# A graph network on one core: 32 of 392 tiles of each pass by source picked by TensorE with one-hots instead of gathered

## The edit

In the three passes by source, 32 of the 98 groups (`PICKS`) lose their last gather. That tile is made on TensorE instead. VectorE multiplies the identity by the tile's 128 node numbers, and TensorE multiplies that by ones, so that every partition holds all 128 numbers in PSUM. ScalarE takes, for each of the 25 node tiles j, the absolute distance |number - (128 j + partition)| and then relu(1 - distance), five node tiles at a time, which is one where the node is the partition's and zero elsewhere. TensorE multiplies the 25 one-hots by the 25 tiles of AGG, summed in PSUM, and VectorE links the tile from there. There are two sets of one-hots and four PSUM banks for picked tiles. The one-hots lie in the space (YBASE) that held the turned tiles YT; these now lie in C, where the own term overwrites each after it has been read.

```diff
--- before.py
+++ after.py
@@ -1246,15 +1246,29 @@
         def nothing_beside(st, name):
             return {}
 
-        def edge_pass(name, index, ops, mask, weighted, beside=nothing_beside):
+        def edge_pass(name, index, ops, mask, weighted, beside=nothing_beside, picks=()):
 
             op0, op1 = ops
             U = 2 * SETS
+            pick_of = {g: i for i, g in enumerate(picks)}
+            CH, BITS = 5, NT // 5
+            hot_rows, diag, node_of, key = carve(YBASE, ((2, NT, P), F32), ((2, P), F32), ((NG,), F32), ((NT,), F32))
+            def dmas(g):
+                return sum(GT - (k in pick_of) for k in range(g % SETS, g + 1, SETS))
             with Stage(nc, name) as st:
                 got = gathered
                 stored = [st.sem(f"stored{b}") for b in range(OB)]
                 moved, linked = (st.sem(n) for n in ("moved", "linked"))
-                mv = st.stack.enter_context(nc.psum_tensor(f"{name}_mv", [P, 4, 2 * D], F32))
+                if weighted:
+                    mv = st.stack.enter_context(nc.psum_tensor(f"{name}_mv", [P, 4, 2 * D], F32))
+                if picks:
+                    keyed, laid, spread, apart, hots, used = (st.sem(n) for n in ("keyed", "laid", "spread", "apart", "hots", "used"))
+                    rows_ps = st.stack.enter_context(nc.psum_tensor(f"{name}_pr", [P, 2, 512], F32))
+                    made_ps = st.stack.enter_context(nc.psum_tensor(f"{name}_pm", [P, 4, 512], F32))
                 side = beside(st, name)
                 flat = side.get("flat", True)
 
@@ -1282,16 +1296,41 @@
                             eng.wait_ge(moved, 2 * (g - SETS + 1))
                         elif g >= SETS:
                             eng.wait_ge(linked, GT * (g - SETS + 1) + 8)
-                        for k in range(GT):
+                        for k in range(GT - (g in pick_of)):
                             t = g * GT + k
                             eng.indirect_dma_start(G[:, q * GT + k, 0:D], None, T,
                                                    bass.IndirectOffsetOnAxis(ap=index[:, t:t + 1], axis=0)).then_inc(got[q].sem, 16)
 
                 @block.tensor
                 def _(eng):
+                    def spread_nodes(i):
+                        if i < len(picks):
+                            eng.wait_ge(laid, i + 1)
+                            if i >= 2:
+                                eng.wait_ge(hots, (i - 1) * BITS)
+                            eng.matmul(rows_ps[:, i % 2, 0:P], ones[:, :], diag[:, i % 2, :], start=True, stop=True).then_inc(spread, 1)
+                    def pick(g, q, turn):
+                        if g not in pick_of:
+                            return
+                        i = pick_of[g]
+                        if i == 0:
+                            spread_nodes(0)
+                        spread_nodes(i + 1)
+                        if i >= 4:
+                            eng.wait_ge(linked, (picks[i - 4] + 1) * GT + 8)
+                        for c in range(BITS):
+                            eng.wait_ge(hots, i * BITS + c + 1)
+                            for j in range(c * CH, (c + 1) * CH):
+                                n = P if j < NT - 1 else LAST
+                                last = eng.matmul(made_ps[:, i % 4, 0:D], hot_rows[0:n, i % 2, j, :], AGG[0:n, j, :], start=j == 0, stop=j == NT - 1)
+                            last.then_inc(used, 1)
                     early, late = beside_on("tensor", eng)
-                    if early or late:
-                        pipelined(NG, U, eng, *early, *late, flat=flat)
+                    steps = [*early, *([(pick, 0)] if picks else []), *late]
+                    if steps:
+                        pipelined(NG, U, eng, *steps, flat=flat)
                     if "tensor_end" in side:
                         side["tensor_end"](eng)
 
@@ -1307,7 +1346,25 @@
                                                       scale=WE[:, ds(g * GT + (2 * h + k), 1)])
                             last.then_inc(moved, 1)
 
+                    def one_hots(g, q, turn):
+                        if g in pick_of:
+                            i = pick_of[g]
+                            if i == 0:
+                                eng.wait_ge(keyed, 2)
+                            eng.wait_ge(spread, i + 1)
+                            for c in range(BITS):
+                                if i >= 2:
+                                    eng.wait_ge(used, (i - 2) * BITS + c + 1)
+                                at = slice(c * CH, (c + 1) * CH)
+                                for j in range(c * CH, (c + 1) * CH):
+                                    last = eng.activation(hot_rows[:, i % 2, j, :], rows_ps[:, i % 2, 0:P], ACT.Abs, bias=key[:, j:j + 1])
+                                last.then_inc(apart, 1)
+                                eng.wait_ge(apart, i * BITS + c + 1)
+                                eng.activation(hot_rows[:, i % 2, at, :], hot_rows[:, i % 2, at, :], ACT.Relu, bias=1.0, scale=-1.0).then_inc(hots, 1)
                     early, late = beside_on("scalar", eng)
+                    early = [*early, *([(one_hots, 5)] if picks else [])]
                     steps = [*early, *([(move, 0)] if weighted else []), *late]
                     if steps:
                         pipelined(NG, U, eng, *steps, flat=flat)
@@ -1322,8 +1379,11 @@
                                 eng.wait_ge(stored[q % OB], turn * (U // OB * 16) + q // OB * 16)
                             if not weighted:
                                 if k == 0:
-                                    got[q % SETS].arrived(eng, turn * (U // SETS * GT) + (q // SETS * GT + GT))
+                                    got[q % SETS].arrived(eng, dmas(g))
                                 here = G[:, q % SETS * GT + k, 0:D]
+                                if k == GT - 1 and g in pick_of:
+                                    eng.wait_ge(used, (pick_of[g] + 1) * BITS)
+                                    here = made_ps[:, pick_of[g] % 4, 0:D]
                             else:
                                 if k % 2 == 0:
                                     eng.wait_ge(moved, g * 2 + (k // 2 + 1))
@@ -1335,15 +1395,27 @@
                             behind = O[:, q % OB, k - 1, :] if k else O[:, (q - 1) % OB, GT - 1, :]
                             eng.scalar_tensor_tensor(O[:, q % OB, k, :], behind, mask[:, ds(g * GT + k, 1)], here, op0, op1).then_inc(linked, 1)
 
+                    def lay_out(g, q, turn):
+                        if g in pick_of:
+                            i = pick_of[g]
+                            if i >= 2:
+                                eng.wait_ge(spread, i - 1)
+                            eng.tensor_scalar(diag[:, i % 2, :], ident[:, :], node_of[:, g:g + 1], None, ALU.mult).then_inc(laid, 1)
+                    if picks:
+                        eng.tensor_copy(node_of[:, :], index.rearrange("p (g k) -> p g k", k=GT)[:, :, GT - 1]).then_inc(keyed, 1)
+                        eng.tensor_scalar(key[:, :], iota_b[:, 0:NT], -float(P), iota_p[:, 0:1], ALU.mult, ALU.subtract).then_inc(keyed, 1)
+                        eng.wait_ge(keyed, 2)
+                    picking = [(lay_out, 7)] if picks else []
                     early, late = beside_on("vector", eng)
-                    pipelined(NG, U, eng, *early, (link, 0), *late, flat=flat, head=0 if flat else U)
+                    pipelined(NG, U, eng, *early, *picking, (link, 0), *late, flat=flat, head=0 if flat else U)
                     if "vector_end" in side:
                         side["vector_end"](eng)
             for q in range(SETS):
-                got[q].close(GT * ((NG - q + SETS - 1) // SETS))
-        YT = YBASE[:, 0:2 * NP].rearrange("p (k n) -> p k n", k=2)
+                got[q].close(dmas(NG - 1 - (NG - 1 - q) % SETS))
+        CT = C[:, :, 0:D].rearrange("p t (k n) -> p t k n", k=2)
         BNS, BMV, BF = sb("BNS", [P, 2, 7, 6]), sb("BMV", [P, 2, 2]), sb("BF", [P, 2, 2])
 
         def batch_norm(name, layer, gather, w1=None, table=None, out_rows=None):
@@ -1400,16 +1472,15 @@
                         if t + 2 < NT:
                             cross(t + 2)
                     for t in range(NT):
-                        nodes = slice(t * P, (t + 1) * P)
                         if t % u == 0:
                             eng.wait_ge(normed, (t // u + 1) * 2)
                         if t >= 4:
                             eng.wait_ge(moved, t - 3)
                         for k in range(2):
                             if w1 is not None:
-                                last = eng.matmul(ps[:, t % 4, 0:D], YT[:, k, nodes], w1[:, k, :], start=k == 0, stop=k == 1)
+                                last = eng.matmul(ps[:, t % 4, 0:D], CT[:, t, k, :], w1[:, k, :], start=k == 0, stop=k == 1)
                             else:
```

(18 more changed lines are left out.)

## The computation

```python
N, E, D = 3125, 50000, 256          # the shapes of src, dst and x here
for l in range(3):
    xi, xj = x[src], x[dst]
    e = relu((xj - xi) @ thetas[l].T + xi @ phis[l].T)
    agg = segment_max(e, src, num_segments=N)
    agg = where(agg < -1e30, 0.0, agg)
    mu, var = agg.mean(axis=0), agg.var(axis=0)
    x = relu((agg - mu) * rsqrt(var + 1e-5) * gammas[l] + betas[l])
```

## The kernel as it stood

| what | value |
|---|---|
| time, median of 3 | 5857.95 us (5855.79 to 5866.92) |
| profiled execution: its own time, its span | 5843.88 us, 5842.1 us |
| GpSimd busy over the span | 3366.3 us, 58% |
| VectorE busy | 3033.6 us, 52% |
| TensorE busy | 1608.4 us, 28% |
| ScalarE busy | 1018.7 us, 17% |
| DMA traffic over the span | 153 GB/s |

### Profiler output for the unedited kernel

The page is one execution under the profiler, slowest core; times in us unless marked ns, Lnnn a source line. Parts: engine busy times, 40 slices in busy tenths (PEclk is TensorE's granted clock), DMA queues, the critical chain, the costliest instruction groups (busy, mean ns, idle before and its releaser), DMA issues. The chain is left out here.

```text
span 5842.1 us, 34938 instructions
## 1 busy us (share of the span) xinstructions
PE 1608.4 (28%) x7148; PEld 1077.3 (18%) x7148; DVE 3033.6 (52%) x9035; ACT 1018.7 (17%) x2614; POOL 3366.3 (58%) x3435
## 2 busy tenths in 40 slices
PE   5111053444634446444452000130004200050003
PEld 4110042222422224311121000120003100040003
DVE  5577444444534445577776777663333333233333
ACT  3223323333223333200002111120001000010002
POOL 3566635556256553466655666327773777637772
PEclk8555575555755556766666555565556555575556
DMA  3545534545245452255534566326652565436552
GB/s 104 165 158 179 182 98 157 163 155 168 87 149 166 159 166 73 93 178 180 176 128 125 185 189 188 107 74 206 207 191 86 194 202 188 152 118 205 190 188 72
DMA packets 319655, 898.09 MB, mean 154 GB/s; under 512 B 75371, under 2 KB 111576, under 8 KB 319320
## 3 DMA queue, kind: packets, MB, share of 16 engines
q0 software_dynamic: 161760, 439.40, 27.1%
q1 hardware_dynamic: 157688, 456.53, 20.5%
HBM read 449.86 MB, written 445.80 MB: 153 GB/s over the span
## 5 line engine op out<-in xcount | busy, mean ns | idle before, releaser
L1287 POOL DMA_INDIRECT WORK<-table,SRCI x1568 | 1509.1, 962 | 1141.1 <-issue 502.9
L1287 POOL DMA_INDIRECT WORK<-table,BYSRC x1176 | 1200.4, 1021 | 659.0 <-issue 505.2
L1336 DVE SCALAR_TENSOR_TENSOR WORK<-WORK,LOWE 128x256 f32<-128x256 f32 x1564 | 759.7, 486 | 1112.4 <-DMA WORK<-table,BYSRC 374.2
L1336 DVE SCALAR_TENSOR_TENSOR WORK<-WORK,NST,e_mv 128x256 f32<-128x256 f32 x1173 | 562.6, 480 | 568.8 <-issue 384.6
L1306 ACT ACTIVATE e_mv<-WORK,WE 128x256 f32<-128x256 f32 x1176 | 485.8, 458 | 329.4 <-DVE WORK L1336 228.3
L1641 POOL DMA_INDIRECT WORK<-table_attention,SRCI x392 | 374.8, 956 | 196.0 <-issue 117.8
L990 PE MATMUL bn_ps<-ident,WORK 128*128 128x128 f32 x6 | 2.0, 433 | 1333.3 <-DVEq L148 531.9
L897 PE MATMUL e_rb<-ARENA 98*128 98x128 bf16 x392 | 114.7, 293 | 748.6 <-ACT ARENA L913 665.4
L961 PE MATMUL e_hi<-ARENA 128*128 128x392 bf16 x392 | 188.9, 482 | 345.7 <-remote 164.8
L899 PE MATMUL e_ra<-ARENA 98*128 98x32 f32 x784 | 249.0, 412 | 0.0
L990 PEld LDWEIGHTS bn_ps<-ident,WORK 128*128 128x128 f32 x6 | 0.9, 204 | 1335.1 <-issue 1335.1
(11 more groups left out here) (355 smaller groups left out, 4557.8 us busy)
## 6 DMA issues: line engine op xcount, KB each, us to landing
edge_results<-WORK SPq DMA_DIRECT2D x686, 512.0 KB
edge_results_attention<-WORK SPq DMA_DIRECT2D x98, 544.0 KB
WORK<-table,SRCI POOLq DMA_INDIRECT x1568
table<-ARENA SPq DMA_DIRECT2D x35, 640.0 KB, 3.2
WORK<-table,BYSRC POOLq DMA_INDIRECT x1176
WORK<-table_attention,SRCI POOLq DMA_INDIRECT x392
table_attention<-ARENA SPq DMA_DIRECT2D x5, 660.0 KB
X<-in_x SPq DMA_DIRECT2D x4, 640.0 KB
```

Source lines behind the costliest of these rows:

```text
L1287: eng.indirect_dma_start(G[:, q * GT + k, 0:D], None, T, bass.IndirectOffsetOnAxis(ap=index[:, t:t + 1], axis=0)).then_inc(got[q].sem, 16)
L1336: eng.scalar_tensor_tensor(O[:, q % OB, k, :], behind, mask[:, ds(g * GT + k, 1)], here, op0, op1).then_inc(linked, 1)
```

## A guess before measuring

GpSimd's gathers were taken to go on setting the pace of the three passes. From 5858 us, 127 us of gathers came off and 10 us were added for first picks at TensorE's lower clock: 5742 us, range 5715 to 5850.

## Measured

The kernel now needs 1.6% more time.

The kernel became slower: a median of 5953.82 us (5943.47 to 5981.26, 8 runs) against 5858.55 us before (5850.9 to 5869.62, 10 runs), a ratio of 1.0164 with a 95% interval of 1.0147 to 1.018. The forecast was 5742 us, range 5715 to 5850.

A forecast was written before the change was run, and what follows sets the result against it.

The forecast's parts named there:

- The gathers are the pace, one is worth 1.32 us.: In the three passes GpSimd's gathers set the end; 32 fewer save 42 us a pass, 127 us in all.
- A pick takes TensorE 11.6 us, which fits under the 14.9 us of the gathers.: In the passes, 25 products of 0.465 us make a picked tile in 11.6 us, within 14.9 us of gathers.
- ScalarE takes 11 to 14 us a pick, narrowly under.: In the passes, 25 distances and five long ones-minus take 11 to 14 us a picked tile, under 14.9 us.
- The strongest way to the other side is that TensorE is granted the full clock only half of the time: In the passes, TensorE waiting for ScalarE takes 17.4 us a pick; kernel near 6040 us, slower overall given 0.24.
- The turned tiles' move costs nothing.: Moving the turned tiles to the other buffer leaves sizes as they are and should cost nothing.

The follow-up runs named there:

- TensorE's loop: Against the changed kernel, TensorE ran picks 9 to 28 of each pass as a loop, with picks exactly three groups apart: 5928.39 us, ratio 1.0055 to the kernel before.

## Afterwards

### Why the prediction was wrong

- **The main cause.** While GpSimd issues indirect gathers back to back, TensorE and ScalarE are held up. TensorE gets through about 175 records (weight loads and products) and then falls to roughly one each 0.7 us until GpSimd pauses; semaphores that TensorE and ScalarE raise are seen late (a median of 2.9 us for ScalarE's 42 late ones-minus whose semaphore is on record), and what waits for them starts late. The change put 25 products, each two weight loads and two products in the records, on TensorE for each of 96 picked tiles, right beside such gathers. TensorE stood in such slow stretches for 435 us of the three passes, VectorE waited 913.5 us for picked tiles, GpSimd 298.9 us for VectorE, and the passes grew from between 511 and 523 us to between 553 and 565 us. Two runs show that it is the gathers: with a rest of some 2.3 us at every third group of gathers, and nothing else changed, the slow stretches fell to 24 us and the time from 1.0164 to 0.9983 of the kernel before; with one gather a group in place of three or four, there was none left.
- **"The gathers are the pace, one is worth 1.32 us."** Right for the gathers: 32 fewer a pass leave 465 us of gathers, forecast 475. The condition attached to it, that what replaces them keeps up, failed. In no run did the picks keep up with unbroken gathers, so the saving itself was not seen.
- **"A pick takes TensorE 11.6 us, which fits under the 14.9 us of the gathers."** This is the step that failed. The 11.6 us were taken from a batch norm, where 100 such records ran while GpSimd had little to do. The size is right: with a quarter of the gathers a pick takes 11.4 us. But it doesn't hold beside gathers, where a pick took about 17 us (553 us for 32 of them). A rate measured in one stage was carried into another in which a third engine behaves differently. The rows that were read for the passes are of the first, in which TensorE and ScalarE have nothing to do. The second and third pass of the kernel before have the sign: with 25 products of the own term beside the gathers, ScalarE's moves came 19 to 21 us after the products that they wait for.
- **"ScalarE takes 11 to 14 us a pick, narrowly under."** Its own pace was better than that: five distances and a ones-minus (relu(1 - distance)) follow each other in 2.05 us, five times 10.3 us. But it is held up as well. With TensorE's instructions halved at the same number of columns (12 products of 512 columns in place of 24 of 256) the kernel took as long as the kernel before, ratio 1.0, and no less: ScalarE's ones-minus were then late by 426 us in all, and TensorE waited for them.
- **"The strongest way to the other side is that TensorE is granted the full clock only half of the time", 6040 us.** The side was right, the reason wasn't. The granted clock did fall, to 0.80 in 3960 to 4440 us against 0.95 with few gathers; but in one slow stretch, from 4211.4 to 4223.4 us, it is still 1.00 in the first three microseconds, with products of 0.38 us, and 0.50 (1.2 GHz) only after them, with products of 0.58 us, so the lower level follows the hold-up. And with half of the columns in as many instructions, which would have bought back such a loss by the clock, the passes took 550 to 554 us, about as with the change. That the 17.4 us a pick and 560 us a pass of this rival lie close to the measured 17 and 553 to 565 us is chance.
- **"The turned tiles' move costs nothing."** Right: alone it gave a ratio of 0.9996 (0.9981 to 1.0011).
- **What the prediction had at nothing.** After the passes the batch norms got shorter by 14 to 17 us each, and VectorE's last links came 11 to 18 us later. The two nearly cancel, so the sum was spared by luck.

### What to carry to other kernels

Work that is moved from GpSimd's gathers to TensorE or ScalarE is to be counted in instructions, not only in columns or microseconds of busy time, when gathers go on beside it: ask for a stretch of the trace in which both were dense, and if there is none, take the rate as unknown. Here about 6 records a microsecond on TensorE was all that a pass with unbroken gathers bore (1378 loads and 1379 products in 480 us), so fewer and wider products helped and narrower ones didn't. An idle gap that the profile ascribes to "issue" on one engine and to "remote" on another in the same microseconds is a sign to look at what a third engine does, and at how long after its maker's end a semaphore is seen. A short rest there may give back more than it costs, as against the change; against the kernel before it gained 0.2%.

### What the runs showed that I had not expected

- TensorE's slow stretches fit a count of records better than a time: they began 20.6 us after GpSimd resumed with 256 columns a product and 10.4 us after with 128, at 175 and 154 records. The gap of 0.30 us between GpSimd's own gathers stays as it was, and the slow stretch that ended at 4223.4 us did so about three microseconds after GpSimd's last gather.
- What the engines share with the gathers stays open. The late semaphore updates point at how an engine tells that an instruction is done rather than at how it gets the next one. The Trainium skill's page "Runtime: NRT & Kernel Launch", section "Instruction fetch mechanics", says that each engine's code is streamed ahead on its own and that the cost is mostly hidden, and that a taken branch out of the loaded window forces a fetch. No run here shows a fetch as the reason, and TensorE's loop, with no fetch on TensorE's queue for over 300 us and 407 us of slow stretches in the three passes, speaks against it. The Trainium skill's page "NOTIFIC — the notification-queue block", section "7.1 Overflow: three behaviours, one of which stalls the engine", says that the path by which engines send their records can hold an engine back when a queue is full. A count per engine would fit that, but no run here tells it from other causes. Each timed execution has a span and a granted clock of its own on record, as the profiler gives them, so no run tells either what the kernels take when nothing is recorded. Whether the issuing of the gathers or the data that they move does it wasn't separated: with one gather a group their number fell to 126 from 306 in 480 us and their data to 16.39 from 40.11 MB, alike, while the traffic of all DMA fell only to 151 from 172 GB/s, which speaks against the traffic as a whole.
- TensorE's late records waited for nothing that the trace names, and other engines' waits were put down to "remote" or "issue"; only the timelines of three engines side by side showed the pattern.
